# Score products of a second attention as three float32r products, and token loads in two halves, in an eight-core two-block attention kernel

**Profile.** How to read it: one execution, slowest core, us unless ns; L and a number is a source line. 1 busy time by engine, 2 the same in 40 slices (tenths; PEclk the granted TensorE clock), 3 DMA queues, 4 the chain that set the end, 5 groups by cost and what they waited for, 6 DMA issues and landing times.

```text
span 106.8 us, 2212 instructions; the slowest of 8 cores (103.7 to 106.8 us)
## 1 busy us (share of the span) xinstructions
PE 100.9 (94%) x832; PEld 76.7 (72%) x832; DVE 70.2 (66%) x149; ACT 72.7 (68%) x263; POOL 39.1 (37%) x43
## 2 busy tenths in 40 slices
PE   6849999999999999999999999999999999999990
PEld 6747349885547599897888887675996668767850
DVE  0016325999993241083799798976699999997901
ACT  0013024998997596429999999898748959998320
POOL 1000000379436002002005975789500598159100
PEclk9999999999999999999999999999999999999999
DMA  2999999910000000000000000000000001000001
GB/s 25 302 233 312 311 324 341 322 52 3 6 0 3 0 0 6 0 0 0 0 0 0 6 0 0 3 0 0 6 0 0 0 0 49 6 0 0 0 0 49
DMA packets 1881, 6.30 MB, mean 59 GB/s; under 512 B 208, under 2 KB 592, under 8 KB 1616
## 3 DMA queue, kind: packets, MB, share of 16 engines
q1 hardware_dynamic: 1872, 6.18, 18.6%
HBM read 5.92 MB, written 0.26 MB: 58 GB/s over the span
## 4 chain that ended last, share of the span: by engine, by line
PE 65%; ACT 14%; DVE 11%; DMA 5%; POOL 1%; issue 1%; SPq 0%
PE bank L369 51%; ACT probs L853 11%; PE bank L556 10%; DMA wq<-in_wq 5%; DVE nm L718 5%; DVE probs L730 4%; PE bank L433 4%; ACT probsT L861 2%; POOL probs L904 1%; ACT q1T L838 1%; ACT kT L754 1%; DVE rs L725 1%; DVE q1T L708 1%; DVE probsT L737 1%; PE bank L459 1%
## 5 line engine op out<-in xcount | busy, mean ns | idle before, releaser
L904 POOL TENSOR_TENSOR probs<-probs,rs 128x512 f32<-128x512 f32 x24 | 27.0, 1150 | 21.1 <-DVE rs L725 21.1
L853 ACT ACTIVATE probs<-bank,nm 128x256 f32<-128x256 f32 x64 | 29.6, 489 | 2.5 <-DVE nm L718 1.8
L718 DVE TENSOR_REDUCE nm<-bank 128x2 f32<-128x512 f32 x32 | 20.6, 678 | 0.9 <-PE bank L369 0.8
L556 PE MATMUL bank<-small,probs 128*128 128x128 f32 x128 | 16.1, 277 | 0.3 <-DVE probs L730 0.2
L556 PEld LDWEIGHTS bank<-small,probs 128*128 128x128 f32 x128 | 14.0, 142 | 2.7 <-POOL probs L904 1.1
L369 PE MATMUL bank<-k1T,q1T 64*128 64x256 f32 x128 | 15.6, 386 | 0.0
L369 PE MATMUL bank<-probsT,Vp 128*64 128x256 f32 x128 | 14.9, 383 | 0.0
L880 POOL TENSOR_TENSOR E<-E,rs 128x512 f32<-128x512 f32 x6 | 6.2, 1042 | 23.1 <-DVE rs L632 23.1
L853 ACT ACTIVATION_READ_ACCUMULATOR probs<-bank,nm 128x1 f32 x64 | 14.1, 220 | 0.0
L369 PEld LDWEIGHTS bank<-k1T,q1T 64*128 64x128 f32 x128 | 12.2, 186 | 2.3 <-issue 0.7
L775 ACT ACTIVATE E<-bank,nm 128x128 f32<-128x128 f32 x32 | 11.3, 405 | 2.0 <-DVE nm L626 2.0
(11 more groups left out here) (90 smaller groups left out, 132.4 us busy)
## 6 DMA issues: line engine op xcount, KB each, us to landing
w<-in_w SPq DMA_DIRECT2D x2, 1024.0 KB, 17.0
l1w<-in_l1w SPq DMA_DIRECT2D x1, 640.0 KB, 10.3
wo<-in_wo SPq DMA_DIRECT2D x1, 576.0 KB, 8.0
hT<-in_hT SPq DMA_DIRECT2D x1, 512.0 KB, 4.6
CX<-in_ctx SPq DMA_DIRECT2D x1, 512.0 KB, 11.3
xq<-in_xq SPq DMA_DIRECT2D x1, 512.0 KB, 12.5
wq<-in_wq SPq DMA_DIRECT2D x1, 256.0 KB, 5.4
wk<-in_wk SPq DMA_DIRECT2D x1, 256.0 KB, 6.5
```

The lines of the kernel that those rows point to most:

```text
L556: t = e.transpose(pb[:, a:a + 128], probs[:, ring(i, j), qh, kh * 128:(kh + 1) * 128], sm("ident"))
L718: e.tensor_reduce(nm1[:, ring(i, j), :], bank[place["S", i, j]][:, :].rearrange("p (q t) -> p q t", q=2), AX.X, ALU.max, negate=True).then ...
L853: t = e.activation(probs[:, k, qh, :], bank[place["S", i, j]][:, qh * 256:(qh + 1) * 256], ACT.Exp, bias=nm1[:, k, qh:qh + 1], scale=1.0, ...
L904: e.tensor_tensor(probs[:, k, :, :], probs[:, k, :, :], rs1[:, k, :].unsqueeze(2).to_broadcast([128, 2, 256]), ALU.mult).then_inc(pool_ste ...
```

**Starting point.**

| what | before |
|---|---|
| median time of 3 runs (slowest core) | 107.87 us |
| time of the profiled execution | 108.61 us |
| span of its slowest core, core 4 | 106.8 us |
| spans of all cores | 103.7 to 106.8 us |
| TensorE matmul busy (PE) | 100.9 us, 94% |
| VectorE / ScalarE / GpSimd busy | 70.2 / 72.7 / 39.1 us |
| share of the chain that ended last: PE / ACT / DVE / DMA | 65 / 14 / 11 / 5% |

**Computes.**

```python
# block 0: latents x (32,64,256) attend to [ctx, x]; 16 heads of 16; then rmsnorm, MLP with gelu
q = (latents @ q_w + q_b).reshape(b, 64, 16, 16)
kv = (concatenate([ctx, latents], 1) @ kv_w + kv_b)         # 128 tokens
attn = softmax(where(mask, q @ k / 16, -inf)); o = attn @ v
out = rmsnorm(o @ out_w + out_b + latents, postnorm_w)
x = gelu(out @ mlp_w1 + mlp_b1) @ mlp_w2 + mlp_b2 + latents
# block 1: input x (n, 64, 256), context ctx (n, 64, 256); 8 heads of 64 channels, 256 x 256 scores
xn = (x - mu) * rsqrt(var + 1e-5) * gamma + beta            # mean and variance over the whole 64 x 256
q = einsum('oc,ncs->nos', Wq, xn) + bq
k, v = einsum('od,nds->nos', Wkv, ctx) + bkv
att = softmax(einsum('nhqc,nhkc->nhqk', q * 64**-.25, k * 64**-.25))
out = x + einsum('co,nos->ncs', Wo, att @ v) + bo
```

**Change tried.** Scores of block 1: keys and queries are each kept as two float32r tiles. The high one is the biased product rounded to float32r on its way out of PSUM, the low one is the biased product less the high one, again out of PSUM. A unit's scores become high x high + high x low + low x high, each a float32r matmul, accumulated in PSUM. The factor 1/8 moves from the key eviction to the layer-norm factors (gamma, beta) and the query bias. Loads: tokens and key weight come as two transfers (`h0`, `h1`), each with one half of the contracted channels of both, and `K` is split into steps by these halves. The identity moves out of the small-parameter load into that of the value weight, the mask becomes a load of its own of 4 rows, and the order of the later loads changes. There are 42 products of zeros in place of 36. `E0` and `PT0` share memory with `probs` and `probsT`. All engine orders and bank lists are new.

```diff
-WARM = 36
+WARM = 42
 ORDER "PE" (head, and the stretch at the start of block 1)
-        "Q.0 Q.1 K.0 K.1 s.0.0 s.0.1 WS V.1 s.1.0 s.1.1 t0.0.2 V.0 t0.0.0 t0.0.3 t0.0.1 k1.1.1 k1.0.0 o.0 "
+        "K.1.0 K.0.0 K.0.1 Q.0 Q.1 K.1.1 s.0.0 s.0.1 V.0 WS s.1.0 s.1.1 t0.0.1 t0.0.3 V.1 t0.0.0 t0.0.2 Vp.2 "
...
-        "W2.0.0 W2.0.1 y.1 W2.0.2 W2.0.3 W1.1.1 W1.1.2 avg.0 W1.1.0 var.0 W1.1.3 k1.0.1 q1.0.0 q1.0.1 S.0 S.2 "
-        "S.1 S.3 W2.1.0 W2.1.1 W2.1.2 W2.1.3 t.0.1 t.0.0 S.4 S.7 avg.1 t.1.1 t.1.0 t.3.0 var.1 t.3.1 S.5 S.6 "
+        "W1.0.2 W1.0.1 y.1 W2.0.0 W2.0.1 W2.0.2 W2.0.3 W1.1.2 W1.1.3 avg.0 W1.1.1 var.0 W1.1.0 Vp.1 q1.0.0 "
+        "q1.0.1 W2.1.0 S.0 S.1 S.2 W2.1.1 W2.1.2 W2.1.3 S.3 S.6 S.4 t.2.1 t.0.0 t.0.1 t.2.0 avg.1 t.1.0 t.3.1 "
...
 ORDER "SP"
-        "hT wq sm wk wo2 wv l1w ctx xq w2 w1 out.0 out.1",
+        "h0 h1 sm wq msk wv ctx l1w w2 w1 xq wo2 out.0 out.1",
...
 loads and K
+        hk = [sb(f"hk{kt}", [128, 768]) for kt in range(2)]
+        hT = [x[:, 0:512].rearrange("p (b t) -> p b t", b=NB) for x in hk]
+        wk = [x[:, 512:768] for x in hk]
-                    w.wait_ge(loads["hT"], 16)
-                    w.wait_ge(loads["wk"], 16)
-                    for kt in range(2):
-                        t = mm(pb[:, :], wk[:, kt, m * 128:(m + 1) * 128], hT[:, kt, :, :], kt == 0, kt == 1)
-                    t.then_inc(pe_steps, 1)
+                    w.wait_ge(loads[f"h{kt}"], 16)
+                    mm(bank[place["K", m]][:, :], wk[kt][:, m * 128:(m + 1) * 128], hT[kt][:, :, :],
+                       kt == 0, kt == 1).then_inc(pe_steps, 1)
...
 tiles
-        k1T = sb("k1T", [128, 4, NB, 256])
-        q1T = sb("q1T", [128, NB, 4, 256])
+        k1h, k1l = (sb(n, [128, 4, NB, 256], F32R) for n in ("k1h", "k1l"))
+        q1h, q1l = (sb(n, [128, NB, 4, 256], F32R) for n in ("q1h", "q1l"))
...
 PE step S
                     for qh in range(2):
                         q = slice(qh * 128, (qh + 1) * 128)
-                        for j in range(2):
-                            t = mm(pb[j][:, qh * 256:(qh + 1) * 256], q1T[half(j), n, hp, q], k1T[half(j), hp, n, :],
-                                   qh == 0, qh == 1)
+                        for a, b in ((q1h, k1h), (q1h, k1l), (q1l, k1h)):
+                            for j in range(2):
+                                t = mm(pb[j][:, qh * 256:(qh + 1) * 256], a[half(j), n, hp, q], b[half(j), hp, n, :],
+                                       qh == 0 and a is q1h and b is k1h, qh == 1 and a is q1l)
...
 DVE (k1h and q1h also on ACT, as activations with a bias; k1l and q1l only on DVE)
+                elif name == "k1h":
+                    e.tensor_scalar(k1h[:, hp, 2 * p:2 * p + 2, :], bank[place["k1", p, m, g]][:, :].rearrange(
+                        "p (n k) -> p n k", n=2), sm("bk")[:, hp:hp + 1], None, ALU.add).then_inc(dve_steps, 1)
+                elif name == "k1l":
+                    e.scalar_tensor_tensor(k1l[:, hp, 2 * p:2 * p + 2, :], bank[place["k1", p, m, g]][:, :].rearrange(
+                        "p (n k) -> p n k", n=2), sm("bk")[:, hp:hp + 1], f(k1h[:, hp, 2 * p:2 * p + 2, :]), ALU.add,
+                                           ALU.subtract).then_inc(dve_steps, 1)
+                elif name == "q1l":
+                    for i in range(2):
+                        hp = 2 * m + i
+                        t = e.scalar_tensor_tensor(
+                            q1l[:, 2 * p + ab, hp, :], bank[place["q1", p, m, ab]][:, i * 256:(i + 1) * 256],
+                            bq8[:, hp:hp + 1], f(q1h[:, 2 * p + ab, hp, :]), ALU.add, ALU.subtract)
```

More of the change, by code:

```diff
@@ L6 @@
 F32 = mybir.dt.float32
+F32R = mybir.dt.float32r
 BF16 = mybir.dt.bfloat16
@@ L28 @@
 SM_FIRST = SM["ob"][0]
-WARM = 36
+WARM = 42
 ORDER = {
     "PE":
[8 rows of a table removed]
-    "DVE":
[9 rows of a table removed]
-    "ACT":
[7 rows of a table removed]
[8 rows of a table added]
+    "DVE":
[11 rows of a table added]
+    "ACT":
[7 rows of a table added]
     "POOL":
-        "snp.0.2 snp.0.0 snp.0.3 xop snp.1.1 snp.1.3 snp.1.2 rr.0 rr.1 rp.0 Np.0.1 Np.0.0 Np.1.0 Np.1.1 Np.3.0 "
-        "Np.3.1 rp.1 Np.2.1 Np.4.0 Np.2.0 Np.7.0 Np.4.1 Np.5.0 Np.5.1 Np.6.1 Np.6.0 Np.11.0 Np.11.1 Np.8.1 "
-        "Np.10.0 Np.10.1 Np.13.0 Np.13.1 Np.12.1 Np.14.1",
[3 rows of a table added]
     "SP":
-        "hT wq sm wk wo2 wv l1w ctx xq w2 w1 out.0 out.1",
[1 row of a table added]
 }
 BANKS = (
[13 rows of a table removed]
+    "K.1 s.1.0 t0.1.0 o.1 O.1 W1.0.1 avg.0 q1.0.1.0 S.6.1 t1.1.0 Y.0 t1.14.0",
+    "K.0 V.0 s.1.2 o.0 O.0 k1.1.1.1 W1.1.3 q1.0.0.0 S.0.1 S.3.0 t1.2.0 t1.3.1 q1.1.0.0 S.8.1 t1.5.1 t1.6.1 "
+    "S.15.1 S.13.1 t1.13.0",
+    "Q.0 WS.0 t0.0.3 Vp.2.1 k1.1.0.0 W1.0.0 W2.0 Vp.1.1 S.2.0 S.6.0 S.5.0 S.8.0 t1.7.0 S.9.1 t1.11.0 t1.11.1 "
+    "S.13.0 t1.14.1",
+    "Q.1 WS.1 t0.0.1 t0.0.2 k1.0.1.0 Vp.3.0 y.1 Vp.1.0 S.1.1 t1.2.1 avg.1 S.5.1 q1.1.1.1 t1.7.1 S.9.0 t1.10.0 "
+    "t1.9.0 t1.15.1",
+    "s.0.0 V.1 Vp.0.0 t0.1.2 k1.1.1.0 S.0.0 S.3.1 t1.0.1 t1.1.1 q1.1.0.1 t1.4.1 S.10.1 t1.8.0 t1.10.1 S.14.1 "
+    "t1.12.0",
+    "s.0.1 s.1.1 Vp.0.1 t0.1.1 k1.0.0.1 y.0 W1.0.3 W1.1.0 q1.0.1.1 S.2.1 S.4.1 q1.1.1.0 S.11.1 S.15.0 t1.9.1 "
+    "Y.1",
+    "s.0.2 t0.0.0 k1.0.1.1 k1.1.0.1 W1.1.2 q1.0.0.1 S.1.0 t1.0.0 t1.3.0 S.7.1 t1.4.0 t1.5.0 S.10.0 S.12.0 "
+    "t1.8.1 S.14.0 t1.12.1",
+    "s.0.3 s.1.3 Vp.2.0 t0.1.3 k1.0.0.0 Vp.3.1 W1.0.2 W1.1.1 W2.1 S.4.0 S.7.0 t1.6.0 S.11.0 S.12.1 t1.15.0 "
+    "t1.13.1",
 )
@@ L104, in plan @@
         add(name)
-    add("mk", after_=[("sm",)])
+    add("mk", after_=[("msk",)])
     add("qs", after_=[("sm",)])
     for m in range(2):
-        add("K", m, after_=[("hT",), ("wk",)], banks=[("K", m)])
-        add("Ke", m, after_=[("K", m), ("sm",)], empties=("K", m))
-        add("Q", m, after_=[("hT",), ("wq",)], banks=[("Q", m)])
+        for kt in range(2):
+            add("K", m, kt, after_=[(f"h{kt}",), ("K", m, 0) if kt else None], banks=[] if kt else [("K", m)])
+        add("Ke", m, after_=[("K", m, 1), ("sm",)], empties=("K", m))
+        add("Q", m, after_=[("h0",), ("h1",), ("wq",)], banks=[("Q", m)])
         add("Qe", m, after_=[("Q", m), ("qs",)], empties=("Q", m))
     for u in range(2):
-        add("V", u, after_=[("hT",), ("wv",)], banks=[("V", u)])
+        add("V", u, after_=[("h0",), ("h1",), ("wv",)], banks=[("V", u)])
         add("Ve", u, after_=[("V", u)], empties=("V", u))
@@ L123, in plan @@
             add("snp", c, r, after_=[("sn", c, r)])
-            add("t0", c, r, after_=[("snp", c, r), ("sm",)], banks=[("t0", c, r)])
+            add("t0", c, r, after_=[("snp", c, r), ("wv",)], banks=[("t0", c, r)])
             add("te", c, r, after_=[("t0", c, r)], empties=("t0", c, r))
@@ L147, in plan @@
     add("tabe", after_=[("gelu", u, k) for u in range(2) for k in range(4)])
-    add("kbs", after_=[("sm",)])
+    add("qbs8", after_=[("sm",)])
     add("WS", after_=[("l1w",), ("sm",)], banks=[("WS", g) for g in range(2)])
@@ L157, in plan @@
             for g in range(2):
-                add("k1e", p, m, g, after_=[("k1", p, m), ("kbs",)], empties=("k1", p, m, g))
+                add("k1h", p, m, g, after_=[("k1", p, m), ("sm",)])
+                add("k1l", p, m, g, after_=[("k1h", p, m, g)], empties=("k1", p, m, g))
     for n in range(NB):
@@ L173, in plan @@
             for ab in range(2):
-                add("q1e", p, m, ab, after_=[("q1", p, m), ("sm",)], empties=("q1", p, m, ab))
+                add("q1h", p, m, ab, after_=[("q1", p, m), ("qbs8",)])
+                add("q1l", p, m, ab, after_=[("q1h", p, m, ab)], empties=("q1", p, m, ab))
     for i in range(UNITS):
@@ L178, in plan @@
         p, ab = n // 2, n % 2
-        add("S", i, after_=[("q1e", p, hp // 2, ab), ("k1e", p, hp // 2, hp % 2)], banks=[("S", i, j) for j in range(2)])
+        add("S", i, after_=[("q1l", p, hp // 2, ab), ("k1l", p, hp // 2, hp % 2)], banks=[("S", i, j) for j in range(2)])
         for j in range(2):
@@ L197, in plan @@
     return after, takes, gives
-LOADS = ("hT", "wk", "sm", "wq", "wv", "l1w", "ctx", "xq", "wo2", "w1", "w2")
+LOADS = ("h0", "h1", "sm", "msk", "wq", "wv", "ctx", "l1w", "xq", "wo2", "w1", "w2")
 class Waits:
@@ L214, in wait_ge, with build @@
                 self.had[name] = max(least, self.had.get(name, 0))
-def build(nc, hT_d, wk_d, sm_d, wq_d, wv_d, l1w_d, ctx_d, xq_d, wo2_d, w1_d, w2_d, out_d):
+def build(nc, h0_d, h1_d, sm_d, msk_d, wq_d, wv_d, ctx_d, l1w_d, xq_d, wo2_d, w1_d, w2_d, out_d):
     with ExitStack() as es:
@@ L232, in sm @@
             return small[:, a:a + n] if a < SM_FIRST else wo2[:, 512 + a - SM_FIRST:512 + a - SM_FIRST + n]
-        hT = sb("hT", [128, 2, NB, 128])
-        wk, wq, wv = (sb(n, [128, 2, 256]) for n in ("wk", "wq", "wv"))
+        hk = [sb(f"hk{kt}", [128, 768]) for kt in range(2)]
+        hT = [x[:, 0:512].rearrange("p (b t) -> p b t", b=NB) for x in hk]
+        wk = [x[:, 512:768] for x in hk]
```

(130 more changed lines are left out.)

11 lines of the change are left out of this document (4 added, 7 removed), and 59 rows, old and new, of tables (BANKS, ORDER).

**Forecast.** TensorE was taken to bound the kernel nearly everywhere, with VectorE and ScalarE close behind in the second block. 107.9 - 3.0 (head) - 1.5 (scores) + 0.6 (low parts) = 104.0 us; predicted 103.9 us, range 100.8 to 106.8 us.

**Outcome.** Run time went up by 10.1%.

| what | before | with the change |
|---|---|---|
| median time | 114.72 us over 4 runs (107.8, 107.87, 121.56, 122.15) | 118.91 us over 4 runs (118.1 to 119.07) |
| ratio, comparable runs only | | 1.1012, 95% interval 1.0924 to 1.1099 |
| profiled execution | 108.61 us | 118.78 us |
| span of its slowest core | 106.8 us, granted clock 1.00 | 116.6 us (core 5), granted clock 0.82 |
| PE busy | 100.9 us | 112.3 us |

The kernel became 10% slower, though it was forecast 3.7% faster. The ratio sets the two quick runs of the kernel before (107.8 and 107.87 us; its runs at 121.56 and 122.15 us are left out of it, and the clocks of these four are not on record) against all four runs of the change, each of which had cores at 0.82 to 0.83.

What follows compares the result with a forecast made beforehand.

Steps and rivals of the forecast that it cites:

- The head: At the kernel's start, K begins at about 5.6 us and Q and K end near 11 or 12 us: 3.0 us less.
- The scores: On TensorE, 192 one-pass instructions take 14.1 us where 128 instructions took 15.6 us: 1.5 us less.
- the rival way: In the scores, weight loads set the pace at 95 ns each, costing 2.6 us; slower by over 2% had 0.08.
- The low parts of the queries: On VectorE, 16 instructions of about 466 ns add 7.5 us, about 3.2 us net after offsets.
- the 0.6 us of the forecast: Charge for the queries' low parts on a nearly full VectorE and for one delaying the first scores.
- the strongest way to slower: Weight loads cost 2.6 us, low parts stall the second block 3.5 us: 111 us; slower by over 2% had 0.08.

**Why the prediction was wrong.**

The main cause of the measured outcome: with the change the clock granted to TensorE falls to 0.81 of its upper level at about 11 us and stays low to the end, in some or all cores of 10 of 11 executions (the time of the fall is from the one traced execution that had it). A core that loses it takes 116.0 us, one that keeps it 102.05 us, and the slowest core is the metric. The new start brings this about, not the float32r scores. TensorE starts on products of zeros until data land; the change made them 42 instead of 36 and put K, whose data now come first, right behind them without a pause. Below, a cut core is one with a mean clock under 0.90 (all were at 0.81 to 0.83). Executions with cut cores, by what was changed:

| kernel | with cut cores | median us |
|---|---|---|
| before (beside the experiments) | 2 of 39 | 108.4 to 108.9 |
| before (beside the first runs of the change) | 2 of 4 took 121.56 and 122.15 us; clocks not on record | 114.72 |
| before, 68 products of zeros for 36 | 6 of 8 | 123.12 |
| the change | 10 of 11 | 118.91, 118.22 |
| the change with plain float32 scores | 5 of 6 | 123.6 |
| the change, 24 products of zeros for 42 | 1 of 6 | 105.83 |
| the change, no products of zeros | 0 of 6 | 106.18 |
| the same with plain float32 scores | 0 of 10 | 107.95 |
| the change, Q first, so a pause of 1.7 to 3.5 us | 0 of 6 | 109.71 |

The kernels with 68 products of zeros, with plain scores, and with the three products but no products of zeros ran on one chip; the other changed kernels ran on a second one, where the change was run again. Late falls, with a pair of cores at a mean of 0.95, are not in the table: the kernel before had them in 6 of its 39 executions, the one with 68 products of zeros in 3 of 8, among them the two that are not counted.

At the same clock the change is the faster kernel at both levels. Where cores were cut it took 118.1 to 119.73 us and the kernel before 121.83 and 124.24 us; with the full clock its cores took 102.05 us against 104.75 us. The 10% are the price of losing the clock in nearly every execution, set against those executions of the kernel before that took 107.8 us.

The Trainium skill, "TensorE: Matmul & The Clock Gate", Part 1, tells of a peak-current limiter that takes TensorE to 13/16 of its clock once three cores of a die run dense matmuls, and holds it while the load lasts. The level, 0.81, and its lasting to the end agree with the trace of the kernel with the change; that it is a current limit, no run here measured. That three busy cores are enough does not agree: without products of zeros all eight cores were at work, TensorE of the slowest busy 95.0 of 104.2 us, and all 48 clocks of 6 executions were 1.00.

Point by point:

- The head (Q and K behind the products of zeros), forecast at 3.0 us less: the direction was right, the size too small. Q and K ended at 10.94 us in the slowest core, where they ended at 15.1 us, 4.2 us earlier; the forecast had 14.3 us for the latter, from a row that stopped at six of K's eight instructions, and K began at 4.6 us, not 5.6 us. That Q had run at half pace was read rightly, but not from the comparison made (469 ns against 122 ns apart in the scores, where two instructions run at a time): the same eight instructions took 3.75 us before and 1.99 us with the change. The forecast took this gain as free. **The step that failed is that one: Q and K were put at full pace from 5.6 us on, and the other 95 us were left at the clock of the kernel before.** The clock of the rest is worth 13.9 us a core, more than three times the gain, and it depends on how TensorE starts.
- The scores, forecast at 15.6 us down to 14.1 us of TensorE, 1.5 us of time: near the truth. By the same measure they take 13.6 us at full clock, 2.0 us less, and the kernel got 1.8 us of it, measured by taking the three products out of the kernel without products of zeros (107.95 us against 106.18 us, on two chips). Weight loads did not set the pace: two scores start every 0.12 us, so a load and its product take 0.06 us, where the rival way had 95 ns for each load. The 14.1 us was called the middle of 10.3 and 18.2 us, which is 14.25 us; nothing measured stood behind taking a middle, so its closeness is partly luck.
- The low parts of the queries, forecast at 466 ns each and 7.5 us in all: 477 ns each, 7.6 us added up. VectorE rose from 70.2 to 79.0 us in all, with 5.7 us of it in the low parts of the keys. What the low parts cost in time was not measured alone, so the 0.6 us of the forecast stays unchecked.
- The forecast, 103.9 us, is near what the change gives where it keeps the clock: 104.51 us in the one execution in which all cores did, and the full-clock cores of the others agree (102.05 us against 104.75 us before). The head's 4.2 us and the scores' 1.8 us together are more than was gained, so part of them did not reach the end or something else cost more than the forecast had; which of these was not measured. The range of 100.8 to 106.8 us held the time at full clock and not the measured 118.91 us, for it had no term for the clock; the strongest way to slower was looked for in weight loads and VectorE.

Left open: whether it takes the full pace this early in all cores or the lack of a pause before it, since every kernel that took the pause away also had K at or near full pace in all cores (its first six instructions in 2.8 to 3.6 us with the new loads, all eight in 3.7 us with the old). Full pace in some cores is not enough: in the traced execution of the kernel before, cores 0, 2, 3 and 5 ran Q at full pace (1.97 us) from 5.4 to 6.1 us on, after a pause of 0.5 to 1.4 us, and kept the clock. A short pause after the first of the work does not keep the clock either: core 5 of the change paused 0.67 us before Q and lost it. Nor does the start settle it alone: the change was traced once in an execution that kept the clock, with the same head at the same pace, and why one execution in eleven escapes is open. Whether the starts of the cores against one another matter was not tried.

**What to carry to other kernels.**

A faster start for TensorE is not free: on a kernel bound by TensorE, look at the granted clock of every core in several executions, and not at one trace, before a head is called better. Here 18 fewer products of zeros made the same change 2.4% faster than the kernel before instead of 10% slower, though one of its six executions still lost the clock; with no products of zeros at all it was 2.2% faster and none of six did. Two smaller lessons are of reading. A row of a timeline ends where its window ends: check its count before its end is used. And a saving is taken by one measure on both sides: busy time with overlaps counted once (15.6 and 13.6 us here), or starts (13.8 and 11.5 us), not one of each.

**What the runs showed of the hardware.**

- The clock fell by pairs of cores: with the change, 4 and 5 alone or 6 and 7 alone; in the kernel before and in it with 68 products of zeros, 2 and 3 alone; each time with the others at or near 1.00 in the same execution. The Trainium skill, "TensorE: Matmul & The Clock Gate", Part 1, speaks of the whole die; the runs decide, and in the first traced execution of the change all eight cores were at 0.82 to 0.83.
- The fall can come late too: at about 80 us in cores 2 and 3 of the kernel before with 68 products of zeros, in core 3 with a mean clock of 0.949 and a span of 108.8 us. Means of 0.95 in a pair of cores, and about 3 us more, were seen in 4 of 11 executions of the kernel before on one chip and in 2 of 28 on another.
- A clock of 0.50 came to busy engines too: with the change, four of eight cores had it for 3.4 us from about 17.5 us on, with TensorE busy 1.00 of 1 us before and in it.
- At 0.81 the float32r products are worth more than at full clock: cut cores took 120.2 us with plain scores and 116.0 us with the three products, full-clock cores 104.1 and 102.05 us (two chips).
- With Q first, a pause of 3.5 us brought the grant to 0.50, and it stayed there until 13 us although TensorE was busy again from 8.3 us.
